# Full-precision state products in three late LSTM cells of a four-stage kernel, with new instruction orders

**Profile.** The page is one execution under the profiler, slowest core; times in us unless marked ns, Lnnn a source line. Parts: engine busy times, 40 slices in busy tenths (PEclk is TensorE's granted clock), DMA queues, the critical chain, the costliest instruction groups (busy, mean ns, idle before and its releaser), DMA issues.

```text
span 229.6 us, 4907 instructions; the slowest of 8 cores (228.4 to 229.6 us)
## 1 busy us (share of the span) xinstructions
PE 205.9 (90%) x1515; PEld 168.0 (73%) x1515; DVE 191.7 (84%) x658; ACT 161.2 (70%) x453; POOL 56.2 (24%) x90
## 2 busy tenths in 40 slices
PE   7989999999999999999999877796999999999900
PEld 3678988899785878786899566564688777798900
DVE  0299998988985887979888888998899898899995
ACT  1366988874875578958675734449479897959983
POOL 4084112124000000000000021204220447118963
PEclk9999999999999999999999999999999999999995
DMA  5998000000000000000000000000000000000023
GB/s 128 307 334 251 8 4 0 0 6 0 0 3 0 0 3 0 3 0 0 3 0 0 1 0 3 0 4 1 0 3 0 3 1 3 1 3 0 0 71 114
DMA packets 5323, 7.22 MB, mean 31 GB/s; under 512 B 1201, under 2 KB 3761, under 8 KB 5042
## 3 DMA queue, kind: packets, MB, share of 16 engines
q1 hardware_dynamic: 5008, 6.76, 9.7%
...
## 4 chain that ended last, share of the span: by engine, by line
PE 59%; DVE 16%; ACT 9%; issue 6%; DMA 4%; POOL 3%; ACTq 0%; POOLq 0%; DVEq 0%
PE bank L1124 3%; PE bank L1146 3%; PE bank L1126 3%; PE bank L1125 3%; DMA cols<-in_cols_dram 3%; PE bank L1419 3%; ACT gate L1202 3%; PE bank L756 3%; PE bank L446 2%; PE bank L720 2%; PE bank L565 2%; PE bank L1173 2%; PE bank L1174 2%; PE bank L1177 2%; ACT raw L1465 2%
## 5 line engine op out<-in xcount | busy, mean ns | idle before, releaser
L1202 ACT ACTIVATE gate<-bank,cols 128x256 f32<-128x256 f32 (+2 forms) x78 | 38.6, 565 | 17.1 <-PE bank L1177 9.1
L1672 POOL TENSOR_TENSOR tr_rstd<-tr_mv,half 128x4 f32<-128x4 f32 x12 | 12.3, 1025 | 114.6 <-DVE tr_mv L325 114.6
L1124 PE MATMUL bank<-token_high,W_high 128*128 128x256 f32 (+2 forms) x60 | 21.2, 353 | 2.2 <-ACT gate L1202 2.2
L1465 ACT ACTIVATE raw<-bank,tr_top 128x128 f32<-128x128 f32 x64 | 22.5, 401 | 0.2 <-DVE tr_top L1566 0.2
L1221 ACT ACTIVATE gate<-cell 128x512 f32<-128x512 f32 (+2 forms) x22 | 11.3, 520 | 11.9 <-DVE cell L1253 10.1
L1126 PE MATMUL bank<-token_low,W_high 128*128 128x256 f32 (+2 forms) x60 | 19.6, 327 | 0.0
L1125 PE MATMUL bank<-token_high,W_low 128*128 128x256 f32 (+2 forms) x60 | 19.6, 327 | 0.0
L908 POOL TENSOR_TENSOR rstd<-mv,half 128x4 f32<-128x4 f32 x8 | 9.0, 1130 | 28.7 <-DVE mv L325 28.7
L1173 PE MATMUL bank<-state_high,U_high 128*128 128x256 f32 (+2 forms) x48 | 15.0, 325 | 0.8 <-DVE state_high L1270 0.8
L1465 ACT ACTIVATION_READ_ACCUMULATOR raw<-bank,tr_top 128x1 f32 x64 | 15.4, 241 | 0.0
L1124 PEld LDWEIGHTS bank<-token_high,W_high 128*128 128x128 f32 x60 | 11.3, 189 | 4.6 <-issue 3.7
...
## 6 DMA issues: line engine op xcount, KB each, us to landing
...
bg<-bpart SPq DMA_DIRECT2D x9, 0.5 KB, 1.7
```

Source lines behind the costliest of these rows:

```text
L1124: nc.tensor.matmul(bank(t, k, b, g), t["W_high"][:, q, g, :], high, start=True, stop=False)
L1202: nc.scalar.activation(view(L["gate"][g], k, b), bank(t, k, b, g), ACT.Tanh if g == G else ACT.Sigmoid, bias=t["cols"][:, q * GATES + g:q ...
L1465: x = nc.scalar.activation(T["prob"][:, h, k, :], t["psum"][h][:, k, :], ACT.Exp, bias=T["top"][:, h, k:k + 1], accum_out=T["total"][:, h, ...
L1672: nc.gpsimd.tensor_tensor(rs[:, :], mv[:, 0, :, 1], t["half"][:, :], ALU.pow).then_inc(s["norms"][n]["rstd_ready"], 1)
```

**Timings so far.**

| what | value |
|---|---|
| time, median of 3 runs | 231.06 us |
| profiled execution, its own time | 231.4 us |
| its span, slowest of 8 cores | 229.6 us (228.4 to 229.6) |
| PE busy (share of the span) | 205.9 us (90%) |
| DVE busy | 191.7 us (84%) |
| ACT busy | 161.2 us (70%) |
| chain that ended last, by engine | PE 59%, DVE 16%, ACT 9%, issue 6%, DMA 4%, POOL 3% |
| granted TensorE clock, mean by core | 0.981 to 0.987 |

**Computes.**

```python
def _lstm_last(Wih, Whh, bih, bhh, xs):            # xs [N, p, H]
    bias = bih + bhh
    def step(carry, x_t):
        h, c = carry
        g = x_t @ Wih.T + h @ Whh.T + bias         # token product + state product
        i, f, gg, o = jnp.split(g, 4, axis=-1)
        c = jax.nn.sigmoid(f) * c + jax.nn.sigmoid(i) * jnp.tanh(gg)
        h = jax.nn.sigmoid(o) * jnp.tanh(c)
        return ((h, c), None)
    ...
for p in range(1, MAX_SKIP + 1):                   # MAX_SKIP = 4
    nw = Tv // p
    wins = h[:, :nw * p, :].reshape(Bv * nw, p, Hd)
    last = _lstm_last(Wih[p - 1], Whh[p - 1], bih[p - 1], bhh[p - 1], wins)
    h = h.at[:, jnp.arange(nw) * p + (p - 1), :].set(last.reshape(Bv, nw, Hd))
```

**Change tried.** The cells 17, 19 and 21 multiply their f32 state by the f32 weights `raw` in one product per gate, once `hidden` of the cell before is there. The words `hidden_high` and `hidden_low` of cells 15, 17 and 19 are gone from the lists; the counts on the semaphore of the state's parts follow. All four lists are in a new order, from the first words on, and some copies and splits move between ScalarE and VectorE.

```diff
+WHOLE_STATES = (17, 19, 21)
+
+
+def splits_before(k, b):
+    return sum(CELLS[n][2] > 0 and 2 * n + b not in WHOLE_STATES for n in range(k))
...
     def state_products(c):
         k, b = cell(c)
-        p, step = CELLS[k][0], kept_before(k + 1)
+        p, step = CELLS[k][0], splits_before(k + 1, b)
+        if c in WHOLE_STATES:
+            pe.wait_ge(s["hidden"][b], k)
+            for g in gates_of(k):
+                nc.tensor.matmul(bank(t, k, b, g), t["raw"][:, 1, (p - 1) * GATES + g, :], view(L["state"], k, b),
+                                 start=False, stop=True).then_inc(s["gate_done"][b], 1)
+            return
...
     def hidden_low(c):
...
-        dve.wait_ge(s["state_split"][b], 2 * kept_before(k + 2) - 1)
+        dve.wait_ge(s["state_split"][b], 2 * splits_before(k + 2, b) - 1)
...
 VECTOR = """
...
-    kept_part:13 hidden:13 copy_first:15 fresh_kept:20 kept_part:20 split_low:17 hidden:20 split_high:19 fresh_part:15
-    t_res0:0 hidden:15 hidden_high:15 hidden_low:15 t_stats0:0 t_moments0:0 split_low:19 fresh_kept:17 t_norm0:0
-    t_res0:1 kept_part:17 split_low:21 hidden_high:17 hidden:17 hidden_low:17 t_stats1:0 t_moments1:0 t_scale:0
-    fresh_kept:19 kept_part:19 t_shift:0 hidden_high:19 hidden:19 hidden_low:19 t_skip:0 t_stats0:1 t_moments0:1
-    fresh_kept:21 kept_part:21 hidden:21 t_norm0:1 t_res0:2 t_stats0:2 t_max:0 t_max:1 t_max:2 t_moments0:2 t_stats1:1
...
+    kept_part:13 hidden:13 copy_first:15 fresh_kept:20 kept_part:20 split_low:17 hidden:20 fresh_part:15 t_res0:0
+    hidden:15 t_stats0:0 t_moments0:0 split_high:19 split_low:19 t_norm0:0 split_high:21 t_res0:1 split_low:21
+    fresh_kept:17 kept_part:17 t_stats0:1 hidden:17 t_moments0:1 t_stats1:0 t_moments1:0 fresh_kept:19 kept_part:19
+    t_scale:0 hidden:19 t_shift:0 t_skip:0 fresh_kept:21 t_norm0:1 kept_part:21 hidden:21 t_res0:2 t_stats0:2
...
 TENSOR = """
-    first_fill:0 fuse:0 keys:0 fuse:1 values:0 keys:1 scores:0 sum_squares:0 keys:2 values:1 scores:1 scores:2
+    first_fill:0 fuse:0 keys:0 fuse:1 keys:1 values:0 scores:0 sum_squares:0 keys:2 values:1 scores:1 scores:2
...
```

More of the change, by code:

```diff
@@ L97 @@
 TENSOR = """
-    first_fill:0 fuse:0 keys:0 fuse:1 values:0 keys:1 scores:0 sum_squares:0 keys:2 values:1 scores:1 scores:2
+    first_fill:0 fuse:0 keys:0 fuse:1 keys:1 values:0 scores:0 sum_squares:0 keys:2 values:1 scores:1 scores:2
     squaring:0 turn_probs:0 fuse_layer_1:0 squaring:1 keys:3 mix:0 sum_diagonal:2 turn_probs:1 squaring:2 values:2
-    mix:1 squaring:3 scores:3 squaring:4 turn_probs:2 values:3 sum_diagonal:5 turn_x:4 squaring:5 mix:2 scores:4
-    turn_probs:3 squaring:6 values:4 squaring:7 turn_x:5 mix:3 sum_diagonal:8 scores:5 squaring:8 turn_x:6
@@ L102 @@
[L102 to L121, removed]
@@ L122 @@
-    t_turn_probs:15 m_turn:2 t_turn_inv:3 t_mix:3 m_turn:3 m_up:1 t_out:3 m_down:0 m_down:1 m_turn:4 m_up:2 m_up:3
-    m_down:2 m_turn:5 m_down:3 m_up:4 m_up:5 m_down:4 m_turn:6 m_down:5 m_turn:7 m_up:6 m_up:7 m_down:6 m_down:7
+    mix:1 squaring:3 scores:3 squaring:4 turn_probs:2 values:3 sum_diagonal:5 turn_x:4 squaring:5 mix:2 squaring:6
+    scores:4 turn_probs:3 squaring:7 values:4 turn_x:5 mix:3 sum_diagonal:8 scores:5 squaring:8 turn_x:6 turn_probs:4
+    squaring:9 scores:6 mix:4 squaring:10 values:5 turn_probs:5 sum_diagonal:11 turn_x:7 squaring:11 mix:5 squaring:12
@@ new lines @@
+    scores:7 squaring:13 values:6 sum_diagonal:14 turn_probs:6 squaring:14 values:7 squaring:15 mix:6 squaring:16
+    turn_probs:7 spread_1:0 sum_diagonal:17 mix:7 squaring:17 project_1:0 squaring:18 spread_1:1 spread_2:0
+    squaring:19 project_1:1 project_2:0 spread_2:1 spread_1:2 project_2:1 token_products:0 sum_diagonal:20 project_1:2
+    squaring:20 spread_1:3 token_products:2 project_1:3 spread_2:2 squaring:21 spread_2:3 squaring:22 token_products:4
+    sum_diagonal:23 project_2:2 project_2:3 token_products:6 squaring:23 state_products:6 squaring:24 token_products:1
@@ new lines @@
+    squaring:25 rayleigh_product:0 token_products:3 token_products:8 rayleigh_sums:0 token_products:10
+    state_products:10 token_products:5 token_products:12 state_products:12 token_products:7 state_products:7
+    token_products:14 fill_products:9 token_products:16 token_products:9 state_products:16 fill_products:11
+    token_products:11 state_products:11 token_products:18 state_products:18 token_products:13 state_products:13
+    token_products:20 state_products:20 fill_products:15 token_products:15 t_turn_h:0 token_products:17
@@ new lines @@
+    state_products:17 t_turn_h:1 token_products:19 t_spread:0 t_project:0 state_products:19 token_products:21
+    state_products:21 t_turn_x1:0 t_mask:0 t_mask:1 t_mask:3 t_keys:0 t_queries:0 t_mask:2 t_turn_h:2 t_scores:0
+    t_spread:1 t_project:1 t_turn_h:3 t_values:0 t_fill:4 t_mask:4 t_mask:6 t_turn_x1:1 t_fill:5 t_queries:1
+    t_spread:2 t_keys:1 t_project:2 t_mask:7 t_values:1 t_turn_probs:0 t_turn_probs:1 t_turn_probs:2 t_mask:5
+    t_turn_probs:3 t_scores:1 t_turn_inv:0 t_turn_x1:2 t_mix:0 t_keys:2 t_queries:2 t_spread:3 t_out:0 t_turn_probs:4
@@ new lines @@
+    t_project:3 t_values:2 t_turn_probs:5 t_fill:8 t_turn_probs:6 t_turn_probs:7 t_mask:10 t_mask:9 t_mask:8 t_mask:11
+    t_scores:2 t_turn_inv:1 t_mix:1 t_turn_x1:3 t_out:1 t_keys:3 t_mask:12 t_values:3 t_queries:3 t_mask:13
+    t_turn_probs:8 t_turn_probs:9 t_turn_probs:10 t_mask:14 t_mask:15 t_scores:3 t_turn_probs:11 t_turn_inv:2 m_turn:0
+    t_mix:2 m_turn:1 t_turn_probs:12 t_out:2 m_fill:0 t_turn_probs:13 t_turn_probs:14 m_up:0 t_turn_probs:15 m_turn:2
+    t_turn_inv:3 t_mix:3 m_turn:3 m_up:1 t_out:3 m_down:0 m_down:1 m_turn:4 m_up:2 m_up:3 m_turn:5 m_down:2 m_down:3
@@ L124 @@
+    m_up:4 m_up:5 m_turn:6 m_down:4 m_down:5 m_turn:7 m_up:6 m_up:7 m_down:6 m_down:7
 """
 SCALAR = """
[L126 to L134, removed]
@@ L135 @@
-    tanh_cell:12 split_high:16 gates:7 gates:14 tanh_cell:7 tanh_cell:14 gates:9 tanh_cell:9 gates:16 tanh_cell:16
-    split_high:20 split_high:13 gates:11 tanh_cell:11 gates:18 tanh_cell:18 gates:13 tanh_cell:13 gates:20
-    split_high:17 tanh_cell:20 gates:15 tanh_cell:15 gates:17 split_high:21 tanh_cell:17 t_copy_m1:0 gates:19
+    copy_values:0 copy_keys:2 exps:0 copy_values:1 keep_square:0 copy_probT:0 exps:1 copy_keys:3 copy_probT:1 exps:2
+    copy_values:2 keep_square:3 keep_square:4 normalise_a:0 copy_probT:2 copy_xT:4 exps:3 copy_values:3 keep_square:6
@@ new lines @@
+    normalise_a:1 copy_probT:3 slopes:4 copy_xT:5 normalise_a:2 exps:4 slopes:5 copy_xT:6 copy_values:4 exps:5
+    slopes:6 keep_square:10 normalise_a:3 copy_values:5 copy_probT:5 copy_xT:7 exps:6 keep_square:12 normalise_a:4
+    slopes:7 copy_values:6 copy_probT:6 exps:7 copy_values:7 keep_square:16 copy_probT:7 copy_m1:0 normalise_a:5
+    relu_1:0 keep_square:18 copy_m1:1 normalise_a:6 keep_square:19 copy_m2:0 copy_m2:1 high_W:2 normalise_a:7 gates:0
+    high_W:3 tanh_cell:0 copy_m1:3 gates:2 tanh_cell:2 keep_square:21 copy_m2:2 keep_square:22 copy_m2:3 gates:4
@@ new lines @@
+    tanh_cell:4 relu_2:2 relu_2:3 gates:6 gates:1 tanh_cell:6 tanh_cell:1 split_high:10 gates:8 tanh_cell:8 gates:3
+    tanh_cell:3 gates:10 tanh_cell:10 split_high:7 hidden_high:10 gates:5 tanh_cell:5 gates:12 tanh_cell:12
+    split_high:16 gates:7 gates:14 tanh_cell:7 tanh_cell:14 split_high:11 split_high:18 gates:9 tanh_cell:9 gates:16
+    hidden_high:9 tanh_cell:16 hidden_high:16 gates:11 tanh_cell:11 split_high:20 gates:18 tanh_cell:18 gates:13
+    tanh_cell:13 gates:20 split_high:17 tanh_cell:20 gates:15 tanh_cell:15 gates:17 t_copy_m1:0 tanh_cell:17 gates:19
@@ L138 @@
     tanh_cell:19 gates:21 t_copy_x1T:0 tanh_cell:21 t_copy_k:0 t_copy_q:0 t_copy_m1:1 t_exps:0 t_exps:1 t_exps:2
-    t_copy_v:0 t_copy_x1T:1 t_exps:3 t_copy_q:1 t_copy_v:1 t_copy_pT:0 t_copy_pT:1 t_copy_pT:2 t_copy_pT:3
-    t_copy_inv:0 t_copy_x1T:2 t_exps:4 t_copy_k:2 t_exps:5 t_exps:6 t_exps:7 t_copy_v:2 t_copy_pT:4 t_copy_pT:5
+    t_copy_x1T:1 t_copy_q:1 t_exps:3 t_copy_k:1 t_copy_v:1 t_copy_pT:0 t_copy_pT:1 t_copy_pT:2 t_copy_pT:3
+    t_copy_inv:0 t_copy_x1T:2 t_exps:4 t_exps:5 t_copy_q:2 t_exps:6 t_copy_pT:4 t_exps:7 t_copy_v:2 t_copy_pT:5
@@ L141 @@
     t_copy_pT:6 t_copy_pT:7 t_norm2:0 t_copy_inv:1 t_exps:8 t_copy_x1T:3 t_exps:9 t_exps:10 t_exps:11 t_copy_q:3
[L142 to L145, removed]
@@ L146 @@
-    m_norm1a:5
+    t_copy_pT:8 t_copy_pT:9 t_copy_pT:11 t_exps:12 t_exps:13 t_exps:14 t_exps:15 t_copy_pT:13 t_copy_pT:14
+    t_copy_pT:15 m_copy:2 m_gelu:0 m_gelu:1 m_copy:3 m_gelu:2 m_gelu:3 m_copy:4 m_gelu:4 m_gelu:5 m_gelu:6 m_gelu:7
+    t_norm2:3 m_copy:5 m_norm3:1 m_gelu:8 m_gelu:9 m_gelu:10 m_gelu:11 m_copy:6 m_norm3:2 m_norm3:3 m_copy:7 m_gelu:12
+    m_gelu:13 m_gelu:14 m_gelu:15 m_norm3:4 m_norm3:5 m_norm1a:0 m_norm1a:1 m_norm3:6 m_norm1a:2 m_norm3:7 m_norm1a:3
+    m_norm1a:4 m_norm1a:5
@@ L147 @@
 """
 VECTOR = """
[L149 to L163, removed]
@@ L164 @@
```

(74 more changed lines are left out.)

**After the run.** Faster: a run takes 1.1% less time than it did.

| | before | after |
|---|---|---|
| time, median of 4 runs | 231.06 us (230.96 to 232.38) | 228.58 us (227.82 to 230.88) |
| ratio to before, 95% interval | | 0.9891 (0.9858 to 0.9924) |
| profiled execution, its own time | 231.4 us | 228.64 us |
| spans of its eight cores | 228.4 to 229.6 us | 224.6 to 226.8 us |
| PE / DVE / ACT busy | 205.9 / 191.7 / 161.2 us | 208.1 / 189.6 / 160.9 us |

The account below looks back on a forecast made before the run. It took VectorE and the serial LSTM chain to bound 130 to 150 us: the last state 2 us earlier, 1.2 us kept at the end, zero for the new order, so 229.9 us, range 228.2 to 231.4 us.

Parts of the forecast that it names:

- Where it binds: At 130 to 150 us VectorE is fullest (8.61 and 9.03 of 10 us); the second half's last LSTM cells form a serial chain.
- Six operations at 0.426 us, 2.5 us of VectorE's work: High and low parts of three states: removing six VectorE operations of 256 columns takes 2.5 us of its work away.
- The way through TensorE shortens by 0.5 us per cell, 1.5 us for three: Last LSTM cells: first product to last gate falls from 2.92 to about 2.4 us, 1.5 us for three cells.
- The last state 2 us earlier: Second half's last LSTM state: shorter chain and VectorE's relief together could bring it 2 us earlier.
- A bit more than half of it at the end: Kernel's end: 1.2 us remain, as only transformer groups 2 and 3 depend on it and TensorE is full from 170 us.
- Zero for the new orders: Ahead of 110 us the new order moves words but removes no TensorE work: counted as zero.
- The strongest way to the other side: Reordered words wait for a late releaser on nearly full TensorE: 1.5 us lost, 232.0 us; slower by over 0.2%: chance 0.21.

Follow-up runs that it names:

- the change alone: Cells 17, 19 and 21 in full precision and the six part words dropped, otherwise the old orders, against the kernel before: ratio 0.9921, 1.8 us faster.

**Why the prediction was right, and half as large as it should have been.**

The main cause: six VectorE operations of 256 columns, the high and low parts of three states, are gone from the stretch from 130 us to the transformer's first scores at about 150 us, in which VectorE sets the pace. Putting six operations of the same size back behind the states, with the long products kept, made this stretch 2.5 us longer and took the whole gain (ratio to before 0.9989, where the changed kernel has 0.9891). The new orders behind the second half's cell 15 are the second part, and they pay fully only once the six operations are gone. With the old orders VectorE turned part of its relief into waiting: between the states of cells 15 and 19 it waited 1.07 us before the change and 1.9 us with the change alone, against 0.26 us with the new orders.

- **Where it binds: right.** The forecast named VectorE as the fullest engine at 130 to 150 us and the second half's LSTM as the serial chain. The runs show that VectorE's queue set the pace as long as it had the six operations. In the changed kernel the chain of waits passes at 130 to 146 us mostly through ScalarE's gates (29.5%) and TensorE's products, so a further relief of VectorE isn't shown to pay.
- **Six operations at 0.426 us, 2.5 us of VectorE's work: right.** Put back behind the states they cost 2.5 us up to the transformer's first scores. The Trainium skill, "VectorE: DVE Perf Modes", section on the TRN2 errata, gives an fp32 `tensor_tensor` add of N columns as (N + 151) / 0.96 ns, which makes an estimate of 424 ns for 256; the trace agrees, with 425 and 426 ns.
- **The way through TensorE shortens by 0.5 us per cell, 1.5 us for three: mis-sized, and counted twice.** From first product to last gate cell 21 went from 2.92 to 2.51 us, 0.4 us. But the short products started on the high part before the state was ready; from the end of the state to the last gate it was 2.64 us and became 2.57 us. What else cell 21 gains is the 0.33 us by which the high part held its state back, and that is VectorE's work, already in the 2.5 us. Added over the three cells, state to last gate is 9.4 us before and 8.95 us with the change alone: 0.4 us instead of 1.5 us. With VectorE still making the parts and TensorE on the long products, the stretch from state 15 to state 21 took 18.45 us against 18.50 us with the short ones in the same orders, and the time was the same (0.9963 against 0.9971).
- **The last state 2 us earlier: about right.** From the state of cell 15 to that of cell 21, 18.5 us became 16.7 us, and 16.8 us with the change alone. Since 1.1 us of the latency in that sum wasn't there, the fit is in part luck.
- **A bit more than half of it at the end, because TensorE is full from 170 to 190 us whatever came before: this reason is wrong.** What was gained at the first scores was kept to the end: from there on every kernel but the one before takes 77.2 to 77.9 us on a core that keeps its clock. A full engine behind the stretch starts earlier and ends earlier. What was lost was lost ahead of that: with the old orders 1.6 us at the last LSTM state were 1.1 us at the first scores, because group 0's keys, queries and scores follow the state of cell 19, and that came only 1.1 us earlier.
- **Zero for the new orders: this is the step that failed, a term left at zero.** It was argued from the part ahead of 110 us, and there it holds (with the old order up to cell 15 and the new one behind it, state 15 to the end took 94.8 us, as in the changed kernel on a core with full clock). But the lists are new behind cell 15 too: with the cells changed, new lists there shorten the stretch to the first scores by another 1.1 us (18.6 to 17.5), by giving VectorE other work where it had waited 1.46 us for TensorE's projection of group 0. Without the change all new lists together shorten it by 0.4 us.
- **Two terms that nobody had priced.** Before had a stall of 0.76 us on VectorE near its end (an idle 0.23 us put down to issue, and a 0.68 us operation that takes 0.15 us elsewhere); it is gone in all the others, and why isn't known. Against that, after's TensorE fell to 1.2 GHz for over 3 us on four of eight cores, behind a 1.54 us gap at 155 us. Those cores take 78.8 us from the first scores on, the four others 77.3 to 77.4 us, so it costs 1.4 to 1.5 us on the core that it hits.

The forecast was a gain of 1.2 us. Measured in the traces, state 15 to the end: 1.1 us for the cells, 1.1 us for the orders behind cell 15, 0.75 us for the stall, 3.0 us in all on a core with full clock, and 1.5 us on a core whose clock fell. The time fell by 2.5 us. In the profiled execution state 15 also came 0.8 us earlier than before, which is no more than such a mark varies between executions, and the four slowest cores (226.3 to 226.8 us, the others 224.6 to 225.3) are the four whose clock fell. With four idle products in the gap no core fell, and the time was 228.36 us against 228.58 us, while before, timed beside it, had 232.0 us instead of 231.1 us. So what the fall costs the whole kernel, whose slowest core counts, is not shown.

The strongest way to the other side was reordered words that wait for a late releaser on TensorE and cost 1.5 us. Part of it came: in the new order TensorE waits 1.54 us for ScalarE at 155 us. The wait itself cost nothing measurable, since the cores that kept their clock take 77.3 to 77.4 us as without it; the fall behind it cost 1.4 to 1.5 us where it came.

The Trainium skill, "TensorE: Matmul & The Clock Gate", section "What's actually happening", says that the chip judges activity in windows that run free of the kernel's start. What the traces show fits: the same gap of 1.54 us was followed by a fall on core 0 and by none on core 5, and in five kernels with this gap on 10 of 40 cores.

**What to carry to other kernels.**

In a stretch where one engine's operations stand back to back, count the operations that it loses there, at full price, and look at which words its list can bring forward in their place; a shorter way through an engine that waits anyway is not added on top. Then look where the relieved engine waits now: here a new order turned waits of 1.9 us into 0.26 us. A full engine later on did not absorb the lead, it passed it on. Count a cell's latency from the operation that everything waits for, not from the first product. After such a change look for the gaps that it opened on TensorE, per core: behind one of 1.54 us the clock fell on some cores, which lost 1.5 of 3.0 us there.

**What the runs showed that had not been expected.**

- TensorE at 1.00 of its clock was idle for 1.54 us and then ran at 0.50 (1.2 GHz) from about 156.5 to 160 us on cores 0, 3, 4 and 7 and not on 1, 2, 5 and 6, in one execution of one program. Over five kernels with this gap it was 10 of 40 cores, and none of 24 in the three without it.
- One VectorE instruction on 128x2 elements took 0.68 us in the same place on all eight cores of the kernel before, and 0.15 us in the same list with six operations fewer ahead of it; with the new orders it is gone even with the six operations. The cause wasn't tried and stays open.
- The same list of words reached the second half's state of cell 15 at 130.1 to 131.6 us in five profiled executions. That is as much as the stages up to it seemed to gain, so a lead of 0.8 us at such a mark says nothing from one pair of traces.
